# A fused attention and feed-forward block: its steps, prologue, loads and the passage between the two halves put in another order

**Trace summary.** The page is one execution under the profiler, slowest core; times in us unless marked ns, Lnnn a source line. Parts: engine busy times, 40 slices in busy tenths (PEclk is TensorE's granted clock), DMA queues, the critical chain, the costliest instruction groups (busy, mean ns, idle before and its releaser), DMA issues.

```text
span 198.8 us, 7434 instructions
## 1 busy us (share of the span) xinstructions
PE 164.8 (83%) x3021; PEld 126.2 (63%) x3021; DVE 165.3 (83%) x303; ACT 132.9 (67%) x214; POOL 117.9 (59%) x158
## 2 busy tenths in 40 slices
PE   6949869969999989989998879495877898985573
PEld 3738657847887767878866554463645676653572
DVE  6565676793999999997998576979999999989892
ACT  4334368754788767768867786675858888979411
POOL 7562568783788888988844226373444465754530
PEclk9975999996999999999999699879999999999999
DMA  5616269999599966955789000000101021020103
GB/s 139 123 57 127 76 119 139 170 190 177 134 140 133 153 149 133 140 109 109 110 109 107 5 3 0 3 2 0 53 0 53 0 58 53 0 56 0 53 0 106
DMA packets 48283, 16.33 MB, mean 82 GB/s; under 512 B 34711, under 2 KB 47992, under 8 KB 48249
## 3 DMA queue, kind: packets, MB, share of 16 engines
q1 hardware_dynamic: 47954, 15.66, 46.6%
q10 hardware_dynamic: 294, 0.20, 0.4%
HBM read 5.36 MB, written 2.10 MB: 38 GB/s over the span
## 4 chain that ended last, share of the span: by engine, by line
DVE 27%; issue 24%; PE 18%; POOL 15%; ACT 7%; DMA 4%; SPq 3%; DVEq 1%; POOLq 0%; ACTq 0%
POOL y_raw L484 8%; DVE xn_all L730 5%; DVE split L922 3%; PE banks_p L1117 3%; DVE v_blk L764 3%; DVE act_q L943 3%; DMA partsT<-parts 2%; DVE qk_hat L743 2%; DVE banks_p L929 2%; PE banks_p L1086 2%; ACT hz L610 2%; PE banks_p L1071 2%; SPq L314 2%; PE banks_p L1076 2%; ACT probs L545 2%
## 5 line engine op out<-in xcount | busy, mean ns | idle before, releaser
L484 POOL TENSOR_TENSOR y_raw<-g_lo,y_raw 128x1024 f32<-128x1024 f32 x15 | 35.5, 2369 | 27.7 <-DVE split L922 26.9
L545 ACT ACTIVATE probs<-banks_s 128x512 f32<-128x512 f32 x64 | 35.7, 598 | 5.0 <-PE banks_s L1101 5.0
L1213 PEld LDWEIGHTS banks_p<-w,act_q 128*128 128x128 f32 x224 | 27.7, 198 | 6.3 <-DVE act_q L943 6.1
L1213 PE MATMUL banks_p<-w,act_q 128*128 128x128 f32 x224 | 29.2, 285 | 1.6 <-DVE act_q L943 1.6
L1198 PE MATMUL banks_s<-x2T,w 128*128 128x512 f32 x56 | 27.1, 608 | 0.2 <-ACT x2T L603 0.2
L618 ACT ACTIVATE g_lo<-split,gelu_low_at 128x1024 f32<-128x1024 int16 x16 | 18.4, 1148 | 8.8 <-DVE split L922 8.7
L429 POOL TENSOR_TENSOR x_all<-x_all,attn 128x256 f32<-128x256 f32 x16 | 12.6, 786 | 18.5 <-DVE attn L776 18.5
L1117 PEld LDWEIGHTS banks_p<-probs,v_blk 128*32 128x32 f32 x1024 | 16.2, 112 | 10.6 <-ACT probs L545 6.1
L1117 PE MATMUL banks_p<-probs,v_blk 128*32 128x64 f32 x1024 | 19.1, 224 | 4.6 <-issue 2.1
L626 ACT ACTIVATE banks_p<-split,gelu_high_at 128x1024 f32<-128x1024 int16 x16 | 17.9, 1117 | 6.7 <-DVE y_raw L937 6.6
L422 POOL TENSOR_TENSOR parts<-qk_hat,parts 128x512 f16<-128x512 f32 x16 | 18.6, 1164 | 5.7 <-DVE parts L752 5.7
(11 more groups left out here) (112 smaller groups left out, 357.9 us busy)
## 6 DMA issues: line engine op xcount, KB each, us to landing
x_all<-in_x_dram SPq DMA_DIRECT2D x16, 128.0 KB, 3.6
c_in<-in_ctx_dram SPq DMA_DIRECT2D x16, 128.0 KB, 3.7
out_dram<-x_all SPq DMA_DIRECT2D x7, 256.0 KB, 2.3
partsT<-parts SPq DMA_TRANSPOSE x32, 4.5
w<-in_L_ffn_w_dram SPq DMA_DIRECT2D x2, 256.0 KB, 4.4
w_last<-in_L_ffn_w_dram SPq DMA_DIRECT2D x1, 256.0 KB, 3.5
out_dram<-x_all SPq DMA_DIRECT2D x2, 128.0 KB, 1.9
wkv_raw<-in_L_xattn_Wkv_dram ACTq DMA_DIRECT2D x1, 128.0 KB, 2.6
```

The source lines that it names most:

```text
L484: g.tensor_tensor(y_raw[u][:], g_lo[n % 3][:], y_raw[u][:], ALU.add).then_inc(S[f"gelu{u}_done"], 1)
L545: a.activation(probs[s % 2][i][:].rearrange("p t g n -> p (t g n)"), bank_s(i), ACT.Exp).then_inc(S["probs_ready"], 1)
L1213: last = t_.matmul(out, act_q[u][:, c, P * t:P * t + P], w2[:, CH // UNITS * u + c, :], start=False, stop=(u == UNITS - 1 and t == GT - 1 ...
```

**Starting point.**

- time, median of 3 runs: 199.29 us (198.53 to 199.63)
- profiled execution: its own time, its span: 200.57 us, 198.8 us
- mean granted TensorE clock of the profiled execution: 0.957
- busy in the span: PE 164.8, DVE 165.3, ACT 132.9, POOL 117.9 us
- chain that ended last, by engine: DVE 27%, issue 24%, PE 18%, POOL 15%, ACT 7%, DMA 4%

**Task.**

```python
q = rms_norm(heads(layernorm(x) @ Wq.T + bq)) * q_gamma      # 8 features a head
k, v = heads(ctx @ Wkv.T + bkv);  k = rms_norm(k) * k_gamma
x = x + softmax(q @ k.T / sqrt(8)) @ v
h = round256(layernorm(x) @ w1 + b1)                         # to multiples of 1/256
h = round256(piecewise_linear_gelu(h))                       # 33 breakpoints on [-4, 4]
x = x + round256(h @ w2 + b2)
```

**Patch.** The loads of x run one step further ahead, w1 and w2 are loaded before the steps, and the last row of w1 comes as one row that TensorE spreads over the partitions, where a DMA broadcast it; w1 less that row is formed in the prologue. The copies of v's bias go from VectorE to ScalarE. In a VectorE step the mean square, the statistics and heads_out now come first, then normalise, highs and bias_v of the same step, then ln2_statistics and norm_x2. In steps from the sixth on the variance of x goes through the logarithm and exponential of ScalarE with the others (variances), where GpSimd raised it to a power. In the passage TensorE turns the last keys, and ScalarE copies them, where a DMA turned them; the last lows and one copy each of x2T and outT go to VectorE; the second hidden products of the first group come at another place. In a feed-forward group f_out takes the group two back and stands between rise and slope of unit 0; norm_x2 comes ahead of the split of unit 0, in three groups where it was in two; TensorE does both second products (down) of the group before in line. The diff leaves out new semaphore names, indices into the doubled rms_inv, the four copies of v's bias on ScalarE, and most of the waits that go with them. Its parts follow in the order SyncE, GpSimd (variances, step, passage), ScalarE (group, passage), VectorE (step, prologue, group, passage), TensorE (spread row, group, passage).

```diff
-                for which in range(2):
+                for which in range(2 if s < STEPS - 1 else 1):
...
             load_c(2, 0)
             guarded(sp, guard)
+            load_x(4)
+            sp.dma_start(w1[:], w1_d).then_inc(S["w1_loaded"], 16)
+            sp.dma_start(w2[:], w2_v).then_inc(S["w2_loaded"], 16)
             for s in range(STEPS):
+                if runs(s + 5, STEPS):
+                    load_x(s + 5)
                 if runs(s + 3, STEPS):
                     load_c(s + 3, (s + 1) % 2)
-                if runs(s + 4, STEPS):
-                    load_x(s + 4)
-                if s == 3:
-                    sp.dma_start(w1[:], w1_d).then_inc(S["ffw_loaded"], 16)
-                if s == 4:
-                    sp.dma_start(w1_last[:], w1_d[DIM - 1:DIM, :].to_broadcast([P, FF])).then_inc(S["ffw_loaded"], 16)
-                if s == 5:
-                    sp.dma_start(w2[:], w2_v).then_inc(S["ffw_loaded"], 16)
...
+
+            def variances(i):
+
+                first, last = 0, 2
+                if runs(i + 5, STEPS):
+                    wait(pool, "ln_stats", i + 6)
                 else:
-                    wait(pool, "y_rstd", s - Y_LAST - 1)
-                    g.tensor_scalar(var_eps[:, 2:4], var, 1.0 / DIM, LN_EPS, ALU.mult, ALU.add).then_inc(S["y_var"], 1)
-                    pool.wait_ge(S["y_var"], s + 1)
-                    wait(pool, "xn2_ready", 2 * (s - 1))
-                    g.tensor_tensor(y_rstd_t[s % 2][:], var_eps[:, 2:4], minus_half[:, 2:4], ALU.pow).then_inc(S["y_rstd"], 1)
+                    first = 2
+                if runs(i - 2, STEPS):
+                    wait(pool, "ln2_stats", i - 1)
+                    last = 4
+                wait(pool, "ms_logged", i + 3)
+                g.tensor_scalar(ms[:, X_AT + first:X_AT + last], stats[i % 2][:, first:last, 2], DH / DIM, DH * (LN_EPS - RMS_EPS),
+                                ALU.mult, ALU.add).then_inc(S["var_ready"], 1)
...
             def step(i):
-                if runs(i - 3, STEPS) and i < STEPS - 2:
-                    residual(i - 3)
+
+                if runs(i - 2, STEPS):
+                    residual(i - 2)
+                lows(i + 2)
+                variances(i)
+                if runs(i + 4, STEPS):
+                    centre_x(i + 4)
+                    scale_x(i + 4)
                 if runs(i + 3, STEPS):
-                    centre_x(i + 3)
-                if i >= 1:
-                    pieces(i + 1)
-                if runs(i - 3, STEPS) and i >= STEPS - 2:
-                    residual(i - 3)
-                if runs(i - 3, STEPS):
-                    rate_y(i - 3)
-                if runs(i + 3, STEPS):
-                    rate_x(i + 3)
-                if i < 1:
-                    pieces(i + 1)
-                if runs(i + 3, STEPS):
-                    scale_x(i + 3)
+                    shift(i + 3)
...
 
-            step(STEPS + 1)
-            for gr in range(GROUPS - 1):
+            residual(STEPS - 3)
+            f_interpolate(0, 0)
+            rate_y(STEPS - 3)
+            residual(STEPS - 2)
+            f_interpolate(0, 1)
+            residual(STEPS - 1)
+            for gr in range(1, GROUPS - 1):
                 f_interpolate(gr, 0)
-                if gr == 0:
-                    step(STEPS + 2)
+                if gr <= 2:
+                    rate_y(STEPS - 3 + gr)
                 f_interpolate(gr, 1)
...
 
                 n = UNITS * gr
                 unit(gelu_high, n + 1)
+                if gr == 0:
+                    copy_x2(2)
                 unit(gelu_low, n + 2)
+                if gr == 0:
+                    copy_outT(STEPS - 2)
                 unit(round_hidden, n + 3)
+                unit(gelu_high, n + 2)
                 if gr >= 1:
                     round_out_ff(gr - 1)
-                unit(gelu_high, n + 2)
+                if gr == 0:
+                    copy_outT(STEPS - 1)
                 unit(gelu_low, n + 3)
                 unit(round_hidden, n + 4)
                 if gr + 3 < GROUPS:
...
             copy_x2(0)
             for i in range(4):
                 exps(STEPS - 3, i)
+            act.wait_ge(S["k_turned"], 1)
+            act.wait_ge(S["scores_ready"], 4 * (STEPS - 2))
+            a.activation(partsT[1][:, 1, :, :, :].rearrange("p t k n -> p (t k n)"), bank_turn_k, ACT.Copy).then_inc(S["k_copied"], 1)
             copy_outT(STEPS - 4)
-            for i in range(4):
-                exps(STEPS - 2, i)
-            copy_x2(1)
-            copy_outT(STEPS - 3)
-            for i in range(4):
-                exps(STEPS - 1, i)
+            for s in range(STEPS - 2, STEPS):
+                for i in range(4):
+                    exps(s, i)
             a.preload_act_table(ACT.Gelu)
             gelu_low(0, 0)
-            copy_outT(STEPS - 2)
             gelu_high(0, 0)
             gelu_low(0, 1)
             round_hidden(1, 0)
-            copy_outT(STEPS - 1)
-            copy_x2(2)
...
 
             def step(i):
-                if runs(i + 1, STEPS):
-                    normalise(i + 1)
-                    highs(i + 1)
+                mean_square(i + 2)
+                if runs(i + 5, STEPS):
+                    ln_statistics(i + 5)
+                if runs(i - 2, STEPS):
+                    heads_out(i - 2)
+                normalise(i + 2)
+                highs(i + 2)
+                bias_v(i + 2)
+                if runs(i - 2, STEPS):
+                    ln2_statistics(i - 2)
                 if runs(i - 3, STEPS):
-                    ln2_statistics(i - 3)
-                if runs(i + 4, STEPS):
-                    ln_statistics(i + 4)
-                if runs(i - 4, STEPS):
-                    norm_x2(i - 4)
-                if runs(i + 2, STEPS):
-                    mean_square(i + 2)
-                    bias_v(i + 2)
-                if runs(i - 2, STEPS) and i < STEPS - 3:
-                    heads_out(i - 2)
+                    norm_x2(i - 3)
...
                                 -1.0, LOWEST_SHIFT, ALU.mult, ALU.max).then_inc(S["g_done"], 1)
 
             guarded(dve, guard)
+            kv = bkv_rep[:].rearrange("p (h d e) -> p h d e", d=DH, e=2)
+
+            def split_biases(stage):
+
+                bias_parts(slice(0, B_END), stage, "b_ready")
+
             mean_square(0)
             ln_statistics(2)
+            normalise(0)
+            highs(0)
+            bias_v(0)
+            ln_statistics(3)
             dve.wait_ge(S["bkv_loaded"], 16)
-            kv = bkv_rep[:].rearrange("p (h d e) -> p h d e", d=DH, e=2)
-            for half in range(2):
-                rows = slice(64 * half, 64 * half + 64)
-                for gg in range(2):
-                    setup(v.tensor_copy(bv_rep[rows, :, gg, :], kv[rows, 8 * gg + half:8 * gg + 8:2, :, 1]), then=False)
-            dve.wait_ge(S["setup_dve"], done)
-            bias_v(0)
...
             dve.wait_ge(S["b_zeroed"], 1)
-            for stage in range(2):
-                bias_parts(slice(0, B_END), stage, "b_ready")
-            step(0)
-            for stage in range(2, 5):
-                bias_parts(slice(0, B_END), stage, "b_ready")
-            for i in range(1, STEPS - 2):
+            split_biases(0)
+            mean_square(1)
+            split_biases(1)
+            split_biases(2)
+            normalise(1)
+            highs(1)
+            bias_v(1)
+            ln_statistics(4)
+            dve.wait_ge(S["w1_loaded"], 16)
+            dve.wait_ge(S["w1_row_spread"], 1)
+            v.tensor_tensor(w1[:], w1[:], bank_s(3), ALU.subtract).then_inc(S["ffn_ready"], 1)
+            mean_square(2)
+            split_biases(3)
+            split_biases(4)
+            normalise(2)
+            highs(2)
+            bias_v(2)
+            ln_statistics(5)
+            for i in range(1, STEPS - 3):
                 step(i)
-                if i == 7:
-                    dve.wait_ge(S["ffw_loaded"], 16 * 3)
-                    v.tensor_tensor(w1[:], w1[:], w1_last[:], ALU.subtract).then_inc(S["ffn_ready"], 1)
-            normalise(STEPS - 1)
-            highs(STEPS - 1)
-            heads_out(STEPS - 5)
-            norm_x2(STEPS - 6)
+            last = STEPS - 1
+            mean_square(last)
+            normalise(last)
+            highs(last)
+            dve.wait_ge(S["hi_ready"], last + 1)
+            v.tensor_tensor(low_slot[last % 2], qk_hat[:].rearrange("p w t (h d) -> p w (t h) d", d=DH), high_slots[last % 2][:, :, :, 0, :],
+                            ALU.subtract).then_inc(S["lo_ready"], 1)
+            heads_out(last - 4)
+            bias_v(last)
+            ln2_statistics(last - 4)
+            norm_x2(last - 5)
...
 
             def group(gr):
                 f_rise(gr, 0)
+                if gr == 1:
+                    heads_out(STEPS - 1)
+                if gr >= 2:
+                    f_out(gr - 2)
                 f_slope(gr, 0)
                 if gr == 0:
```

(147 more changed lines are left out.)

67 lines of the change are left out of this document (40 added, 27 removed).

**Forecast.** VectorE was taken to bound the kernel wherever the change acts, with gains only from its gaps. Front, passage and feed-forward terms summed to 9.2 us, of which 7 was taken: 192.3 us, range 187 to 198.

**Effect.**

| | before | changed |
|---|---|---|
| time, median | 199.46 us (198.53 to 199.98, 4 runs) | 188.2 us (187.17 to 188.87, 4 runs) |
| profiled execution, its span | 200.57 us, 198.8 us | 187.55 us, 185.8 us |
| busy: PE, DVE, ACT, POOL | 164.8, 165.3, 132.9, 117.9 us | 160.4, 153.8, 132.3, 104.7 us |

What follows compares the result with a forecast made beforehand.

Steps and rivals of the forecast that it cites:

- the passage: Between attention and feed-forward: starting the next scores and second hidden product earlier closes most of VectorE's 5 us idle, net 3 us.
- the front: First steps: earlier loads, no w1 row broadcast and bias copies on ScalarE return about half of VectorE's waits for squares, 2 us.
- the attention steps: Steady attention steps: VectorE busy nearly without a gap, 19.48 of 20 us, with the same work per step, so nothing counted.
- the pairs in the groups: Feed-forward groups: normalisation pairs ahead of the split save 2 x 1.66 us, less 1.0 for a third pair, 2.3 us.
- the result two groups back: Feed-forward groups: this result no longer waits 0.37 us for ScalarE, in five groups 1.9 us.
- some gaps would turn into waits on TensorE: TensorE, 9.05 of 10 us busy from 150 to 160, takes over some gaps, so 7 of the 9.2 us is counted.
- The rival: Attention steps: normalise stalls 0.8 us for ScalarE in each of twelve steps, costing 9.6 us, near 200; slower given 0.11.

**Why the prediction was right: faster, and by more than forecast.**

The forecast was 192.3 us (187 to 198) and the time 188.2. The direction and the range held, and the passage was sized about right. The other terms were not: the front, the attention steps and the pairs in the groups gained more than forecast, and the result two groups back lost. That the time still lay in the range is in part luck, since these errors offset each other. Of the three larger gains only that of the pairs in the groups came by the mechanism that the forecast named.

- The main cause of the gain is one mechanism in two places: VectorE's pair of normalisations no longer falls beside a GpSimd instruction. The forecast had it for the feed-forward groups (a pair of 2.67 us to become 1.0, 2.3 us in all). It was undersized: the pair takes 0.60 us. Put behind the split again in the changed kernel, the pairs took 2.67 us and the kernel 193.9 us, 5.7 more; moved ahead alone in the kernel before, they took 0.60 us, and groups 1 and 2 gained 3.2 us by the trace. From the rise of group 1 to that of group 3 the whole change gained 4.7 us; the 1.5 us beyond the pairs were not taken apart. The 1.01 us that was taken for a pair alone came from a row at 107.38 us, beside which GpSimd added a residual from 107.31 to 108.05 us.
- For the attention steps the forecast counted nothing, since VectorE was busy without a gap and had the same work. That step of the argument failed: busy time held waits. The same pair took 1.50 us there beside GpSimd's lows and takes 0.59 now, and an undisturbed step went from 5.69 to 5.12 us. With the pair put back beside lows the step was 6.39 us and the kernel 194.9 us, 6.7 more; with x's power left on GpSimd the pair stayed short, but VectorE waited 1.03 us for that power, and the kernel took 2.1 us more.
- The Trainium skill (SBUF — State Buffer, "Who interferes with whom") says that VectorE in its two-port modes, which tensor_scalar can enter when its operands allow it, shares a port pair with GpSimd as a lock, and that whichever issues second is blocked for the other's whole instruction. The trace agrees: with the pair put behind the split again the interpolation ran from 123.41 to 125.77 us, and VectorE's next instruction started at 125.77.
- Of the 6.8 us that twelve steps of 0.57 us less would give, 3.0 arrived in the two traces. Part of the rest went in the step behind normalise of step 3, 6.63 us long, in which TensorE waited 1.62 us for the DMA that turns the parts. Another part went in stops of TensorE: in the midst of 64 equal products it stands still without anything the profile shows it waiting for.

Timeline of TensorE, changed kernel, and the longest such stop of the kernel before:

```profile
60.37 0.75 PE L1183 MATMUL banks_p<-probs,v_blk 128*32 128x64 f32 x37
62.61 0.64 PE L1183 MATMUL banks_p<-probs,v_blk 128*32 128x64 f32 x27 [1.50 <-issue]
...
45.08 0.32 PE L1117 MATMUL banks_p<-probs,v_blk 128*32 128x64 f32 x7 [1.91 <-issue]
```

Such stops come to 4.1 us from 24 to 100 us in the changed kernel, and to 2.6 to 4.3 us in nine other traces with steps of 5.1 us; with steps of 5.7 us it was 2.1 and 0.9 us, with 6.05 us 1.1 and with 6.39 us 1.4 us. So the slower steps had less of them, which goes some way to explain why 0.93 us more a step cost only 2.1 us in all; no run shows that the length of the step is the cause. The stops stand at fixed places of the program: counted in recorded weight loads and matmuls from the start, all 50 of them behind 20 us, in 14 traces, lie within 3 of 1343, 2358, 2611, 2868, 3119, 3374, 3627 or 4894, each a multiple of about 254 behind the first. The one at 1343 is in all 14 traces, and falls on the last of the 64 products in the changed kernel and on the seventh from the end in the kernel before. So they belong to the place in TensorE's instruction stream and not to the product they fall on.

- The front was to gain 2 us, by shorter waits for the squares through earlier loads and the bias copies on ScalarE. These waits did not shrink: 1.74 and 2.30 us before, 2.54 and 1.67 us after, at the same two steps. The front still gained 4.6 us by normalise of step 3, by VectorE's order: with the old order of the first three steps, the bias copies among it, the kernel took 191.98 us, 3.8 more. With the loads of the weights back in the steps it took 188.03 us, no more by the times, though normalise of step 15 came 1.5 us late in its trace.
- The passage was to gain 3 us and gained 2.3 up to the rise of group 1. The scores came earlier and the Gelu's wait went, but the second hidden product did not come earlier: it ended 14.1 us behind normalise of step 15, where it was 12.4, since TensorE waited 1.75 us for the last exponentials and then ran at the low clock. VectorE waited 3.15 us for it.
- The result two groups back was to gain 1.9 us by taking a wait of 0.37 us out of five groups. It lost: from group 3 to the end the changed kernel is 1.6 us slower. Of this 0.9 us lies in groups 3 to 6, with full groups of 9.08 us against 8.51. Both second products now stand in line between a hidden product and ScalarE's rounding, and the next hidden product waits for what ScalarE does behind that rounding. Moving the copy of x2T alone changed nothing (groups of 9.13 us); moving the hidden rounding as well brought groups of 8.2 to 8.3 us. The other 0.65 us lies behind the rise of group 7: TensorE waits 3.87 us there for the result of two groups back, and the granted clock falls to 0.50 for about 3 us, where before it stays at 1.00. The forecast looked at VectorE's wait and not at the loop through TensorE and ScalarE that the new order closes.
- That some gaps would turn into waits on TensorE, for which 2.2 us were taken off the sum, is borne out in kind: TensorE's share of the chain that ends last went from 18% to 61%.
- The rival, that normalise would wait for the logarithm and exponential now close behind the mean square, did not come: an undisturbed step shows no idle time of VectorE there. Only steps 0, 3 and 15, in which less stands between the two, have waits of 0.36, 0.47 and 0.71 us.

**What to carry to other kernels.**

Before an engine is called full, compare the durations of one instruction form at different places: a form that takes 0.6 us here and 1.5 or 2.7 us there is waiting inside its busy time, and the neighbour that runs beside it at the long places is what to move it away from. When an order is changed to take a small wait off one engine, follow the loop through the other engines that the new order closes; moving one member of such a loop may only hand the wait to the next one. And a gain per step is worth only what the next bound lets through: here less than half of it arrived in the pair of traces. Before two traces are compared stretch by stretch, compare the granted clock in the stretch: the passage as changed took 14.68 to 15.09 us at 1.00 and 15.68 to 16.06 us at 0.89, a difference as large as an edit's effect.

**What the runs showed of the hardware.**

- A pair of normalisations of 128x127 took 0.59 us alone, 1.44 to 1.5 us beside a GpSimd instruction of 1.16 to 1.19 us, and 2.67 us beside one of 2.36 us.
- TensorE stopped for up to 1.9 us at a time in the midst of products that wait for nothing, 0.9 to 4.3 us in a run from 24 to 100 us, always at one of eight places of its instruction stream that lie multiples of about 254 recorded instructions apart. The Trainium skill (Runtime: NRT & Kernel Launch, "Instruction fetch mechanics") says that the sequencer fetches blocks of 256 instructions by DMA and that crossing a border is mostly hidden. The places fit such borders, if some two instructions a block (waits, say) are not recorded, and the page of the profile shows 24 instruction transfers of 0.39 MB in all, as many as TensorE's 6046 recorded instructions fill such blocks. By that reading the crossing was not hidden at these places. Whether the data's transfers hold the fetches up no run here shows: the DMA engines were near 1.00 of their time around most of the stops (1.26 from 60 to 65 us in the changed kernel), not around all.
- The granted clock of TensorE fell from 1.00 to 0.50, its lower level, behind waits of 1.06 and 2.6 us in the prologue, of 1.75 us in the passage and of 3.87 us in the last group, and stayed there for 3 us or longer, 10 us and more in the prologue with the old order. A hidden product of 1.96 us at 1.00 took 3.19 us at a mean of 0.60.
